# An attention and mixture-of-experts kernel: one more batch of shared blocks inside the attention loop

## Chip, cores and metric

The kernel runs on one core of a Trainium2 chip. The metric is the device time of one execution in microseconds. Its engines are TensorE (PE), VectorE (DVE), ScalarE (ACT), GpSimd (POOL) and SyncE (SP), which here issues most DMAs.

## What is computed

Eight batches of 256 tokens of width 512, all float32. Cut to what matters:

```python
h = layernorm(x)
s = coef * (h @ Wq.T) @ ctx.T                 # 256 x 256 scores per batch
s = where(s < 54th largest of the row, -inf, s)
x = x + softmax(s) @ ctx @ Wo.T
h = layernorm(x)
p = softmax(h @ gate_w.T)                     # 16 experts
w, ids = top_k(p, 6); w = w / w.sum()
x = x + sum_e w_e * swiglu(h, w13[e], w2[e])  # inner width 352, routed
      + swiglu(h, sw13, sw2)                  # shared expert, inner width 704
```

## The kernel before

**Two stages.** The first is a software pipeline over the batches. In `iteration(i)` each engine works on several batches at once: scores and top-k of batch i, attention and output projection of i-1, second norm, transposes and router of i-2, and the places of the routed rows of i-3. The second stage runs the feed-forward in blocks of 128 tokens: first the bridge, a few blocks of the shared expert's first half that are written out one by one while the router's last batches are finished, then about a hundred routed blocks, sorted by expert, in loops, then 16 blocks of the shared expert's second half.

**Shared blocks.** The first half of the shared expert is due for all 16 token tiles. `INSIDE = 4` batches (8 tiles) get it inside the pipeline (`shared_gate_up`, `shared_hidden`, `shared_down` on PE, with `shared_tokens`, `shared_silu`, `shared_hid`, `shared_add` on ACT and DVE), in iterations 2 to 5; the other `FIRST = 8` tiles are the bridge.

**Top-k.** 54 of 256 are found on DVE by `first_round`, `top_round` 1 to 4 and `last_rounds`: two MAX8 and two MATCH_REPLACE8 each, one for each tile of the batch. `masked_probs` then masks the exponents. In `iteration` of DVE these rounds stand between the low parts of the float splits (`lo`: PSUM minus its rounded copy, which ACT's `hi` made before), `residual`, `norm_stats`, `positions` and the router.

**Order.** Every engine's order is written out by hand, and each engine is strictly in order; semaphores tie them. `root1` and `root2` on POOL make the reciprocal root for the norms. `ln2_apply` and `router_exp` on ACT and `router_softmax` to `router_weights` on DVE follow one another for a batch. `ranks(b)` on PE and `positions(b)` on DVE give the row numbers of batch b, and `scatter(b, t)` on POOL sends its rows to `sorted_dram` by six indirect DMAs for each tile.

**Between bridge and routed blocks.** When the last `positions` is through, DVE writes `pad_tab` (`pads_ready`). SP then zeroes one block of rows behind each expert's region (16 DMAs, each with a register load from the table), waits for `tables_ready`, for those pads (`padded`) and for all scatters, and loads the first two sorted blocks. Only then it loads the next expert's weights into `raw`, which must have been split into high and low parts (`next_hi_piece`, `next_lo_piece`, `w_ready`). In PE's bridge, `bridge(n)` is `block_transpose(n + 1)`, `hidden_transpose(n - 1)`, `gate_up(n)`, `down(n - 1)`: the last one already transposes the first sorted block.

## Time and profile before

| | us |
|---|---|
| median of 3 runs | 1179.93 (1176.01 to 1181.35) |
| profiled execution | 1180.43 |
| its span | 1178.8 |
| mean granted TensorE clock | 0.979 |
| busy: PE, DVE, POOL, ACT | 1111.6, 562.6, 574.9, 320.8 |

Times of the trace are microseconds from the start of the span. A row of the order of time has start, duration, engine, line, operation, target and sources, count, and in square brackets the engine's idle time before it with what ended it; rows with a count are several instructions. A row of the lines view has count, busy time, mean in ns, then idle time before the group. A row of the windows view has the stretch, its length, the busy time of PE, weight loads, DVE, ACT and POOL with instruction counts, then the granted clock (1.00 is 2.4 GHz, 0.50 is 1.2 GHz), the share of the DMA engines and GB/s. SPq is SP's queue.

### The profile page before, as it was taken

Reading aid. Unit: us, or ns where it says so; the run is one execution under the profiler, and the core shown is the slowest. Engines: PE = TensorE matmul, PEld = TensorE weight load, DVE = VectorE, ACT = ScalarE, POOL = GpSimd, SP = SyncE. Lnnn points to the kernel's source line nnn. Section 1 sums busy time; section 2 is a strip of 40 time slices with the busy share of each in tenths; the row PEclk is TensorE's granted clock in tenths of the full one; section 3 lists DMA queues with packets and bytes.
Section 4 is the critical chain, followed back from the end, with each engine's and each line's share of the span. In section 5 each row is a group of like instructions: output and inputs, shape, how many; then the busy total and the mean of one; then the engine's idle time right before and its main releaser. Section 6 shows DMA issues by size and latency. Waiting matters only on the chain.

```text
span 1178.8 us, 24621 instructions
## 1 busy us (share of the span) xinstructions
PE 1111.6 (94%) x6782; PEld 1035.8 (88%) x6783; DVE 562.6 (48%) x1442; ACT 320.8 (27%) x597; POOL 574.9 (49%) x368
## 2 busy tenths in 40 slices
PE   5779999868969999999999999999999999999998
PEld 4679999757968999999999999999999999899997
DVE  4877888774635333343433334343333333333333
ACT  3444555423321222222222222222222212222221
POOL 3542456556722765442405315415489888674400
PEclk9999999968989999999999999999999999999999
DMA  8275479667771455244244244243397996997721
GB/s 304 89 267 212 147 249 401 246 247 282 289 275 59 159 190 185 81 155 155 76 160 146 82 154 145 91 146 102 134 254 201 211 232 162 200 184 160 173 89 45
DMA packets 91208, 210.36 MB, mean 178 GB/s; under 512 B 10416, under 2 KB 10416, under 8 KB 88608
## 3 DMA queue, kind: packets, MB, share of 16 engines
q0 software_dynamic: 27024, 83.57, 25.8%
q1 hardware_dynamic: 48880, 98.51, 24.6%
q10 hardware_dynamic: 15264, 27.79, 6.4%
q8 instruction: 19, 0.31, 0.1%
q14 instruction: 21, 0.17, 0.0%
HBM read 113.76 MB, written 96.08 MB: 178 GB/s over the span
## 4 chain that ended last, share of the span: by engine, by line
PE 88%; DVE 4%; issue 3%; DMA 2%; SPq 2%; ACT 1%; POOL 1%; DVEq 0%; ACTq 0%; POOLq 0%
PE ps L768 41%; PE ps L791 22%; PE ps L756 5%; PE ps L778 4%; PE ps L676 3%; PE ps L638 3%; PE ps L715 3%; PE ps L660 2%; PE ps L608 2%; PE ps L741 1%; SPq L544 1%; PE ps L699 1%; DVE tail L1170 1%; DVE slots L1170 1%; SPq L545 1%
## 5 line engine op out<-in xcount | busy, mean ns | idle before, releaser
L768 PE MATMUL ps<-slots,tail 128*128 (+1 forms) x3120 | 534.7, 327 | 0.0
L768 PEld LDWEIGHTS ps<-slots,tail 128*128 128x128 f32 x3120 | 500.6, 190 | 0.0
L791 PE MATMUL ps<-slots,tail 128*128 (+1 forms) x1170 | 288.4, 391 | 1.4 <-DVE tail L1170 1.4
L791 PEld LDWEIGHTS ps<-slots,tail 128*128 128x128 f32 x1170 | 215.6, 188 | 39.1 <-DVE tail L1170 1.7
L942 ACT ACTIVATE tail<-ps 128x512 fp32r<-128x512 f32 (+2 forms) x276 | 140.7, 558 | 294.4 <-PE ps L756 271.6
L1805 POOL CAST slots<-raw 128x4352 fp32r<-128x4352 f32 x16 | 62.9, 3932 | 311.3 <-PE ps L791 245.9
L1170 DVE TENSOR_TENSOR tail<-ps,tail 128x512 fp32r<-128x512 f32 (+2 forms) x276 | 165.5, 638 | 60.8 <-ACT tail L942 60.5
L1476 DVE SCALAR_TENSOR_TENSOR arena<-arena,weight,ps 128x352 f32<-128x352 f32 x106 | 61.5, 580 | 265.6 <-ACT arena L1032 265.6
L1850 POOL DMA_INDIRECT acc<-y_dram,rows_y x96 | 148.8, 1550 | 53.7 <-issue 30.2
L1032 ACT ACTIVATE arena<-ps 128x352 f32<-128x352 f32 x130 | 60.3, 464 | 413.4 <-PE ps L768 413.4
L1807 POOL TENSOR_TENSOR slots<-raw,slots 128x4352 fp32r<-128x4352 f32 x16 | 153.4, 9587 | 1.4
L1488 DVE COPY arena<-ps 128x512 f32<-128x512 f32 x106 | 73.3, 691 | 104.9 <-PE ps L791 104.9
L756 PEld LDWEIGHTS ps<-ident,arena 128*128 128x128 f32 x520 | 63.2, 139 | 34.3 <-issue 10.0
L756 PE MATMUL ps<-ident,arena 128*128 128x128 f32 x520 | 78.7, 274 | 14.6 <-DMA arena<-sorted_dram 9.3
L1733 POOL DMA_INDIRECT sorted_dram<-xn_all,idx x72 | 71.3, 991 | 36.1 <-issue 20.4
L778 PE MATMUL ps<-ident,arena 128*128 128x128 f32 x390 | 64.2, 274 | 0.3 <-DVE arena L1473 0.3
L638 PE MATMUL ps<-slots 128*128 128x256 f32 x384 | 50.1, 290 | 8.2 <-DVE slots L1170 8.2
L676 PE MATMUL ps<-slots,tail 128*128 128x512 f32 x192 | 48.6, 412 | 9.2 <-DVE tail L1170 6.8
L638 PEld LDWEIGHTS ps<-slots 128*128 128x128 f32 x384 | 48.5, 197 | 9.6 <-DVE slots L1170 6.3
L676 PEld LDWEIGHTS ps<-slots,tail 128*128 128x128 f32 x192 | 37.9, 200 | 18.1 <-DVE tail L1170 7.4
L778 PEld LDWEIGHTS ps<-ident,arena 128*128 128x128 f32 x390 | 47.0, 142 | 0.8 <-DVE arena L1473 0.5
L1473 DVE TENSOR_TENSOR arena<-arena,ps 128x352 f32<-128x352 f32 x24 | 12.5, 521 | 59.3 <-ACT arena L1032 59.3
(169 smaller groups left out, 850.4 us busy)
## 6 DMA issues: line engine op xcount, KB each, us to landing
y_dram<-zeros SPq DMA_DIRECT2D x14, 2048.0 KB, 13.7
arena<-sorted_dram SPq DMA_DIRECT2D x106, 264.0 KB, 2.7
y_dram<-arena ACTq DMA_DIRECT2D x106, 256.0 KB, 2.0
raw<-w POOLq DMA_DIRECT2D x14, 1408.0 KB, 6.9
raw<-w POOLq DMA_DIRECT2D x28, 256.0 KB, 7.5
arena<-xn_dram SPq DMA_DIRECT2D x24, 256.0 KB, 3.5
sorted_dram<-zeros SPq DMA_DIRECT2D x17, 264.0 KB, 3.7
acc<-x SPq DMA_DIRECT2D x8, 512.0 KB, 8.7
```

What stands on the lines that cost most here:

```text
L638: mm = pe.matmul(ps_qo[:, j, :], w, a, start=n == 0, stop=n == len(prods) - 1)
L676: mm = pe.matmul(ps_proj[t], o, w, start=n == 0, stop=n == len(prods) - 1)
L756: mm = pe.transpose(ps_bx[:, c, :], xb[j][:, c * P:(c + 1) * P], ident[:, :])
L768: mm = pe.matmul(bank, a[:, c, :], slots[:, bass.ds(off + at, INNER)], start=c == 0 and part == 0 and w == 0, stop=c == KC - 1 and part == 1)
L778: mm = pe.transpose(ps_ht[:, c, :], hid[:, c * P:(c + 1) * P], ident[:, :])
L791: mm = pe.matmul(ps_y[j % 2], a[:, c, :], slots[:, bass.ds(off + at, D)], start=c == 0 and part == 0 and w == 0, stop=c == HC - 1 and part ...
L942: act.activation(dst, src, ACT.Copy).then_inc(done, 1)
L1170: dve.tensor_tensor(dst, src, f32(high), ALU.subtract).then_inc(done, 1)
L1488: dve.tensor_copy(ys[j % 2], ps_y[j % 2]).then_inc(y_taken, 1)
L1733: pool.indirect_dma_start(sorted_dram[:, :], bass.IndirectOffsetOnAxis(idx[:, 2 * b + t, k:k + 1], 0), rows_out[b % XN2S][:, t, :], None). ...
L1807: pool.tensor_tensor(slots[:, at + WSET:at + SLOT], raw[:, :], f32(slots[:, at:at + WSET]), ALU.subtract)\
L1850: pool.indirect_dma_start(acc[:, t, :], None, y_dram[:, :], bass.IndirectOffsetOnAxis(rows_y[:, t, k:k + 1], 0), compute_op=ALU.add)\
```

## The change

- `INSIDE` is 5: the shared blocks of batch 4 run inside iteration 6, and the bridge has 6 blocks.
- From iteration 7 on (`HEAVY`) the orders differ: DVE's `light(i)` does the whole top-k and the mask first, then the residual, all four parts of `positions(i - 3)`, the low part of the next probabilities, the norm's statistics and the router in one piece. PE does `ranks` behind the attention and the first transpose of x2 behind it. ACT takes the probabilities of batch 7 in iteration 7. POOL does six scatters ahead of `root2`.
- The ranks of batches 4 to 6 are written to other PSUM banks.
- In iteration 8 `positions(5)` stands ahead of `tokens_lo(0, 0)`. Behind it POOL does nine scatters of batch 5 before `root2(7)`.
- In the bridge, `ranks(6)`, `logits(7)` and `ranks(7)` come earlier, and the pieces of the weight split follow blocks 2 to 5 instead of 3 to 6.
- SP zeroes 12 pads before the first sorted loads and 4 behind them.

```diff
 ROUTED = TOKENS * TOPK // P + EXPERTS
-INSIDE = 4
+INSIDE = 5
+HEAVY = INSIDE + 2
 FIRST = TILES - INSIDE * TPB
...
 OUT_BEHIND = 4
+EARLY_PADS = 12
 FILLS = BATCH - 1
...
         ps_sht = tokens_in_bank[2][:, 0:HC, :]
-        ps_rank = ps[:, 2, HPAD:HPAD + TPB * EXPERTS].rearrange("p (t e) -> p t e", e=EXPERTS)
-        ps_tot = ps[:, 2, HPAD + TPB * EXPERTS:HPAD + (TPB + 1) * EXPERTS]
+        rank_at = [(2, HPAD)] * (HEAVY - 3) + [(7, HPAD)] * (BATCH - 2 - (HEAVY - 3)) + [(3, 0), (2, HPAD)]
+        ps_rank = [ps[:, bank, at:at + TPB * EXPERTS].rearrange("p (t e) -> p t e", e=EXPERTS) for bank, at in rank_at]
+        ps_tot = [ps[:, bank, at + TPB * EXPERTS:at + (TPB + 1) * EXPERTS] for bank, at in rank_at]
         ps_tab = ps[0:1, 2, 0:3 * ROUTED]
...
             sp.wait_ge(probs_ready, TILES)
+            sp.wait_ge(xn2_stored[(BATCH - 2) % XN2S], 16 * len(range((BATCH - 2) % XN2S, BATCH - 1, XN2S)))
             load_block(2, xn2_v, INSIDE * TPB + 2, 0)
...
             sp.wait_ge(pads_ready, 1)
-            for e in range(EXPERTS):
+            def pad(e):
                 row = sp.value_load(pad_tab[0:1, e:e + 1], min_val=e * REGION, max_val=e * REGION + TOKENS)
                 sp.dma_start(sorted_dram[bass.ds(row, P), :], zeros).then_inc(padded, 16)
+                return row
+
+            for e in range(EARLY_PADS):
+                pad(e)
+
             def row_of(n):
...
             sp.wait_ge(tables_ready, 1)
-            sp.wait_ge(padded, 16 * EXPERTS)
+            sp.wait_ge(padded, 16 * EARLY_PADS)
             sp.wait_ge(y_filled, 16 * 2 * FILLS)
...
                     load_sorted(g * UNROLL + j, j, first=True)
+            for e in range(EARLY_PADS, EXPERTS):
+                row = pad(e)
             sp.wait_ge(w_ready, 1 + READY)
...
                 sp.dma_start(sorted_dram[bass.ds(row + m * P, P), :], zeros).then_inc(spare_padded, 16)
+
+            sp.wait_ge(padded, 16 * EXPERTS)

...
                     pe.wait_ge(x1_ready, TILES)
+                    if n == 1:
+                        pe.wait_ge(rank_taken, BATCH - 1)
                 else:
...
                 reached(pe, rank_taken, b)
-                reached(pe, rexp_ready, b + 1)
-                if inside(b + 1):
-                    reached(pe, sht_lo_ready, 2 * (b + 1) + 1)
+                if b < HEAVY - 3:
+                    reached(pe, rexp_ready, b + 1)
+                    if inside(b + 1):
+                        reached(pe, sht_lo_ready, 2 * (b + 1) + 1)
+                elif b < BATCH - 2:
+                    reached(pe, shid_ready, 2 * INSIDE)
+                elif b == BATCH - 2:
+                    reached(pe, x1_ready, TILES)
                 else:
+                    reached(pe, rexp_ready, b + 1)
                     reached(pe, sy_added, 2 * INSIDE)
...
             def iteration(i):
+                light = i >= HEAVY
                 if within(i - 1):
                     transpose_probs(i - 1)
-                if within(i - 2):
+                if within(i - 2) and not light:
                     transpose_x2(i - 2, 0)
...
                     attend(i - 1)
+                if light:
+                    ranks(i - 3)
+                    transpose_x2(i - 2, 0)
                 if inside(i - 2):
...
                     transpose_x(i + 2)
-                if within(i - 3):
+                if within(i - 3) and not light:
                     ranks(i - 3)
...
             transpose_x2(BATCH - 1, 1)
+            ranks(BATCH - 2)
             block_transpose(2, 0)
+            logits(BATCH - 1)
             gate_up(1, 1, 0)
-            ranks(BATCH - 2)
-            logits(BATCH - 1)
             down(0, 0, 0)
+            ranks(BATCH - 1)
             bridge(2)
-            ranks(BATCH - 1)
             bridge(3)
...
+            def probs_hi(b):
+                reached(act, pt_mm, b + 1)
+                reached(act, o_mm, b)
+                hi(pt[0], ps_pt, pt_hi)
+
             def iteration(i):
-                if within(i - 1):
-                    reached(act, pt_mm, i)
-                    reached(act, o_mm, i - 1)
-                    hi(pt[0], ps_pt, pt_hi)
+                if within(i - 1) and i <= HEAVY:
+                    probs_hi(i - 1)
                 if inside(i - 2):
                     shared_tokens_hi(i - 2, 0)
-                if within(i - 2):
+                if within(i - 2) and i < HEAVY:
                     take_x2(i - 2, 0)
...
                     hi(ot[0], ps_qo, o_hi)
+                if i >= HEAVY:
+                    take_x2(i - 2, 0)
                 if i == 1:
...
                     hi_of_wo_and_coef()
+                if within(i) and i >= HEAVY:
+                    probs_hi(i)
                 if within(i - 1):
...
             tokens_hi(2, 2)
+            router_exp(BATCH - 1)
             gate_silu(1)
-            router_exp(BATCH - 1)
             for n in range(2, FIRST):
...
                 gate_silu(n)
-                if n >= 3 and n < 7:
-                    next_hi_piece(n - 3)
+                next_hi_piece(n - 2)
             act.wait_ge(y_filled, 16 * 2 * FILLS)
...
                     queries_lo(i + 1, 1)
-                if within(i - 1):
+                if within(i - 1) and i < BATCH:
                     lo(pt[1], ps_pt, pt[0], pt_hi, i, pt_lo)
...
                 if i == BATCH:
+                    for part in range(4):
+                        positions(i - 3, part)
                     tokens_lo(0, 0)
...
                     ln1_stats(i + 3)
-                if within(i - 3):
+                if within(i - 3) and (i < HEAVY or i > BATCH):
                     positions(i - 3, 0)
...
                     top_max(i, 6, 1)
-                if within(i - 3):
+                if within(i - 3) and (i < HEAVY or i > BATCH):
                     positions(i - 3, 2)
...
                     masked_probs(i)
-                if within(i - 3):
+                if within(i - 3) and (i < HEAVY or i > BATCH):
                     positions(i - 3, 3)
...
+
+            def router(b):
+                router_max(b)
+                for part in range(3):
+                    router_softmax(b, part)
+                for part in range(3):
+                    router_top(b, part)
+                for part in range(3):
+                    router_weights(b, part)
+
+            def light(i):
+                if i == HEAVY:
+                    if within(i + 1):
+                        queries_lo(i + 1, 1)
+                    lo(pt[1], ps_pt, pt[0], pt_hi, i, pt_lo)
+                    shared_add(i - 3, 1)
+                take_first(i)
+                top_round(i, 1)
+                top_round(i, 2)
+                lo(ot[1], ps_qo, ot[0], o_hi, i, o_lo)
+                top_round(i, 3)
+                top_round(i, 4)
+                last_rounds(i)
+                masked_probs(i)
+                sum_inverse(i)
+                residual(i - 1)
+                for part in range(4):
+                    positions(i - 3, part)
+                lo(pt[1], ps_pt, pt[0], pt_hi, i + 1, pt_lo)
+                norm_stats(i - 1, stats2, mv2, ve2, negm2, ln2_var)
+                router(i - 2)

...
             step.order()
-            for i in range(2, BATCH + 1):
+            for i in range(2, HEAVY):
                 iteration(i)
+            for i in range(HEAVY, BATCH):
+                light(i)
+            iteration(BATCH)
             dve.wait_ge(pt_mm, BATCH)
...
             tokens_lo(2, 2)
+            iteration(BATCH + 1)
             hidden(1)
-            iteration(BATCH + 1)
             add_tile(0, 0, INSIDE * TPB)
...
             step.did(dve.tensor_scalar(nblk1[:, :], nblk[:, :], 1.0, None, ALU.max))
+            next_lo_piece(0)
             front(3, 3)
-            next_lo_piece(0)
+            next_lo_piece(1)
             add_tile(2, 2, INSIDE * TPB + 2)
...
             front(4, 0)
-            next_lo_piece(1)
+            next_lo_piece(2)
             add_tile(3, 3, INSIDE * TPB + 3)
...
             front(5, 1)
-            next_lo_piece(2)
+            next_lo_piece(3)
             add_tile(4, 0, INSIDE * TPB + 4)
-            for n in range(6, FIRST):
-                front(n, n % UNROLL)
-                if n == 6:
-                    next_lo_piece(3)
-                add_tile(n - 1, n - 1, INSIDE * TPB + n - 1)
             half_t = TILES // 2
...
-            def scatter(b, t):
-                if t == 0:
+            def scatter(b, t, first=0, last=TOPK):
+                if t == 0 and first == 0:
                     pool.wait_ge(idx_ready, b + 1)
...
                     step.alone()
-                for k in range(TOPK):
+                for k in range(first, last):
...
+            def light(i):
+                split_ctx_n(i)
+                scatter(i - 3, 0)
+                root2(i - 1)
+                scatter(i - 3, 1)
+
             step.did(pool.memset(ident[:, :], 0.0))
...
                       allow_small_or_imprecise_dtypes=True).then_inc(consts_made, 1)
-            for i in range(-2, BATCH):
+            for i in range(-2, HEAVY):
                 iteration(i)
+            for i in range(HEAVY, BATCH):
+                light(i)

...
             pool.wait_ge(pads_zeroed, 2)
+            scatter(BATCH - 3, 0)
+            scatter(BATCH - 3, 1, 0, 3)
             root2(BATCH - 1)
-
-
-            for b in range(BATCH - 3, BATCH):
+            scatter(BATCH - 3, 1, 3)
+
+
+            for b in range(BATCH - 2, BATCH):
                 for t in range(TPB):
...
```

## Rows read from the trace of the kernel before

**Rows 1.** Waits of PE, 180 to 460: total us, times, longest
```profile
PE ps L756 <- DMA arena<-sorted_dram: 9.3, 1, 9.3
```

**Rows 2.** PE in order of time
```profile
223.45 5.74 PE L676 MATMUL ps<-slots,tail 128*128 128x512 f32 x24 [2.46 <-DVE tail L1170]
...
237.48 1.11 PE L648 MATMUL ps<-ident,arena 128*128 128x128 f32 x4 [3.07 <-DVE arena L1235]
...
262.94 1.11 PE L648 MATMUL ps<-ident,arena 128*128 128x128 f32 x4 [3.99 <-DVE arena L1235]
...
273.29 5.74 PE L676 MATMUL ps<-slots,tail 128*128 128x512 f32 x24 [1.93 <-DVE tail L1170]
...
288.79 0.55 PE L778 MATMUL ps<-ident,arena 128*128 128x128 f32 x3 [0.31 <-DVE arena L1473]
```

**Rows 3.** Windows of 2 us, behind PE's gap of 3.07 us
```profile
236.00:238.00 2.00, 0.52 (x3) 0.52 (x4) 1.93 (x11) 0.00 (x0) 0.00 (x0) 0.50 1.05 402
```

**Rows 4.** Lines, 180 to 460: DVE's operations of shared blocks
```profile
L1170 DVE TENSOR_TENSOR slots<-ps,slots 128x512 fp32r<-128x512 f32 x7 | 4.7, 686 | 5.3 <-ACT slots L942 4.5 <-ACT x L942 0.9
...
L1356 DVE TENSOR_TENSOR acc<-ps,acc 128x512 f32<-128x512 f32 x3 | 2.0, 679 | 0.0
...
L1170 DVE TENSOR_TENSOR sht<-ps,sht 128x384 fp32r<-128x384 f32 x3 | 1.6, 546 | 0.0
...
L1347 DVE TENSOR_TENSOR raw<-raw,ps 128x352 f32<-128x352 f32 x2 | 1.0, 522 | 0.0
```

**Rows 5.** DVE in order of time
```profile
240.13 0.19 DVE L1294 TENSOR_TENSOR xn_all<-rexp,rwrec 128x32 f32<-128x32 f32 x1
...
263.14 0.16 DVE L1260 TENSOR_REDUCE rsum<-rexp 128x2 f32<-128x32 f32 x1
...
265.58 0.19 DVE L1294 TENSOR_TENSOR arena<-rexp,rwrec 128x32 f32<-128x32 f32 x1
...
307.38 0.15 DVE L1577 CAST pad_tab<-posbase 1x16 int32<-1x16 f32 x1
```

**Rows 6.** Lines, DVE, 240.8 to 263: the top-k of batch 7
```profile
L1213 DVE MAX8 top<-arena 128x8 f32<-128x256 f32 x12 | 4.5, 414 | 0.0
L1218 DVE MATCH_REPLACE8 arena<-top,arena 128x256 f32<-128x256 f32 x10 | 4.0, 410 | 0.0
```

**Rows 7.** POOL in order of time: scatters (L1733), memset, root2
```profile
263.97 1.05 POOL L1733 DMA_INDIRECT sorted_dram<-xn_all,idx  x1 [4.27 <-DVE idx L1322]
...
278.97 0.52 POOL L1815 MEMSET raw<- 32x512 f32 x1
281.95 0.72 POOL L1715 TENSOR_TENSOR rstd<-ve,neghalf 128x2 f32<-128x2 f32 x1 [2.46 <-DVE ve L1183]
...
284.70 1.04 POOL L1733 DMA_INDIRECT sorted_dram<-arena,idx  x1 [1.54 <-DVE idx L1322]
...
330.85 0.96 POOL L1733 DMA_INDIRECT sorted_dram<-xn_all,idx  x1 [0.30 <-issue]
```

**Rows 8.** ACT in order of time: ln2_apply and router_exp
```profile
283.27 1.52 ACT L960 ACTIVATE xn_all<-acc,shift,rstd 128x512 f32<-128x512 f32 x2 [3.17 <-POOL shift L1717]
284.70 0.41 ACT L1012 ACTIVATE rexp<-ps,rneg 128x16 f32<-128x16 f32 x2
```

**Rows 9.** The chain that ended last, in order of time: start, us, what
```profile
336.46 2.27 DMA sorted_dram<-zeros
...
344.07 5.71 PE ps L768 x24
...
352.60 3.84 PE ps L768 x24
```

**Rows 10.** SP's queue in order of time: pads, then the next weights
```profile
313.82 22.97 SPq L545 DMA_DIRECT2D sorted_dram<-zeros  x16
...
341.32 0.34 SPq L566 DMA_DIRECT2D raw<-w  x1
```

**Rows 11.** SP's sorted loads (L555), 338 to 365
```profile
DMA to landing us min/median/max: 2.5/2.7/5.4
```

## What I expect of the change, and why

> **What bounds the kernel now.** I read the list of PE's waits first, for the stretch in which the attention ends and the routed blocks begin. PE is busy nearly always outside it, and from the first routed block on it works through a fixed list that the change leaves alone. The longest wait of all is 9.3 us, for the first load of sorted rows [rows 1]. PE's order of time gives the others: gaps of 2.46, 3.07 and 3.99 us [rows 2], all for VectorE, whose top-k of batches 6 and 7 is longer than what PE has to do without shared blocks. The windows view shows what a gap does besides: after the 3.07 us gap the granted clock is 0.50, that is 1.2 GHz [rows 3], while the projection after the 2.46 us gap still took its full-speed 5.74 us.
>
> In all PE stands still for some 28 us between 215 and 343 us. No shared block is saved, only moved: the change can win at most this idle time and what the low clock costs.
>
> **Iteration 6, with two shared blocks.** PE's gap of 2.46 us is filled by the first gate_up. VectorE gets seven more operations in iteration 6 and one in 7: by group, two of 0.69, two of 0.55, two multiplies of about 0.5 and one addition of 0.68 [rows 4], 4.2 us less overlaps of 0.08 each, 3.6 us, and about 1 us of waits for ScalarE and for the second gate_up. Its iteration 6 ended with the router weights at 240.3 [rows 5]; it will end at 244.9. Then it converts the probabilities (0.6) and stands at the addition of the second shared half: PE can start that `shared_down` only at 244.8 and needs 2.3 us. The addition ends at 247.7.
>
> **Iteration 7, top-k in one piece.** MAX8 and MATCH_REPLACE8 are 0.41 us each [rows 6]; a round of two and two is 1.44 us by the starts of neighbouring rounds. The first round (1.6), two rounds (2.9), a wait of 0.7 for ScalarE's exponents, the conversion of the attention output (1.2), two rounds, the last ones (5.0 together) and the mask (1.1) end at 260.2; the last probability was masked at 262.9, so attention's own input is 2.7 us early. Inverse and residual (1.6) and all four parts of `positions(4)` (1.7) follow: the rows of batch 4 are known at 263.7. This is just when its first scatter started before, 263.97 [rows 7].
>
> **GpSimd's new order.** This is the term that I take for the largest. GpSimd did `root2(6)` ahead of the scatters of batch 4; now six scatters stand before it. Twelve took 263.97 to 278.97 at the least, 1.26 us each [rows 7], six are 7.4 us: `root2(6)`, 0.95 us, ends at 272.2 though its variance is there at about 268. Queued behind it are ScalarE's two normalizations and `router_exp(5)`, 1.52 and 0.41 us [rows 8], behind that exponent VectorE's `router(5)`, 2.6 us from the sum (263.14) to the weights (265.58) [rows 5], and behind that, on the same engine, the conversion (1.2) that the last projection waits for. So ScalarE is through at 274.2, VectorE at 276.9 and at 278.1. PE meanwhile stands at `ranks(5)`, with a transpose of x2 and the first bridge transpose behind it; after some 6 us of idleness they run at the low clock, and the projection starts at 279 instead of 273.29 [rows 2].
>
> GpSimd goes on without a gap: the other six scatters of batch 4 to 279.6, a memset (0.6), nine scatters of batch 5 (11.4) to 291.6, `root2(7)` to 292.6. The variance that it needs is ready at 289.4 by the projection's new end, so three more us are lost here. Then again ScalarE (1.95) and `router(6)` (2.6), which stands ahead of `hidden(0)` on VectorE (0.6): the transpose of the first hidden block, at 288.79 [rows 2], comes at 297.9, **9.1 us later**. PE's own work would have had it there at about 294, so the extra blocks' PE time is not what costs.
>
> That wait is 3.9 us, of the length of the 3.99 us gap, which did bring the low clock. From the chain of waits, what a restart at that clock costs: gate_up took 5.71 us instead of 3.84 [rows 9], 1.9, with the transposes 2.9. I take 2.5, as some of the stretch is logits, and 0.2 for the logits' new place. Bounds: 0 and 2.9.
>
> **Bridge and pads.** The table of pads is written at 307.38, 18.6 us after that transpose [rows 2, 5]; all that lies between stays on the path, so now at 319.3. SyncE used to reach the pads late, behind the load of block 7, at 312.85; with six blocks the table is the later of the two: SyncE starts 319.4, 6.6 us later. Sixteen pads took 22.97 us, 1.51 each [rows 10]; twelve stand ahead of the first sorted load now, 6.0 us less. The last pad still needs its 2.27 us to land and the load its own [rows 9], so the first sorted rows come **0.5 us later** than at 342.3. The two blocks that the bridge lost, 13.4 us of PE, turn into waiting: PE is done at about 331 and idles for 12 us. The scatters don't decide: 36 of them ran from 284.70 to 331.8 [rows 7]; they now run from 280.2, with `root2` in between, to 328.5 and have some 9 us to land before the twelfth pad at 337.
>
> **Behind the first sorted load.** The fourth piece of expert 0's split now comes behind gate_up(5), that is behind the stall, and ends when PE asks for it (0.1 us). SyncE may load the next weights only after it: at 10.4 us behind the stall's end instead of 1 us before it (341.32 [rows 10]). The third sorted load follows these 2.2 MB and the four last pads, issued some 13.9 us after the stall's end, and PE wants it at 16.2. The nearest row is the landing time of the sorted loads, 2.5 to 5.4 us [rows 11]; the 5.4 is the one that was issued beside the same weights. By 5.4 it lands at 19.3 and PE waits 3.1 us; by 2.5 it waits 0.2. The weights' own drain, from 341.32 to the DMA's quiet at 350.9 in the windows view, puts it at 20. I take 3.4, bounds 0.2 and 3.8.
> The Trainium skill's page DMA: Bandwidth & Descriptors (Queues, rings and completion order) says that descriptors of one queue are consumed in ring order and that the completion count lands only after every earlier write of the same engine. By it the load waits for all of the weights, 3.7 us at PE; the 5.4 us landing agrees, and without that rule the term would be 0.2.
>
> **Sum.** +0.5 +0.1 +3.4 = +4.0 us on the profiled execution, 1180.43 us (span 1178.8 and 1.6 around it), which lies 0.5 above the median of the runs shown: 1184.4.
>
> **The rivals.**
> A, the forecast: all of it, 1184.4; with the clock kept, the third load landing early or GpSimd's chain a little shorter, 1180 to 1187. Chance 0.50.
> B, GpSimd's order is harmless: positions(4) lies so much later, or the variances so much earlier than I make them, that `root2` doesn't wait behind scatters. Then `router(5)` is through at 273.9, the last projection starts at 276, `hidden(0)`'s transpose at 292.6, 3.8 late without a low clock. The table of pads comes at 311.2, the pads begin 1.5 us before the old time, and the sorted rows come 7.4 us earlier, also by the scatters. If the third load is hidden as well, 1173.0; with it, 1176.5. For it speaks that VectorE's times here are a sum over some hundred operations, so that a few us of shift are easily hidden in it; against it that GpSimd's queue is in order and 7.4 us stand in it where I find 4.5 us of slack at most. Chance 0.22.
> C, slower: the third sorted load. If the wait there is over some 3 us, the length of the shortest gap that was followed by 0.50 [rows 2, 3], PE restarts at the low clock and pays 2.9 more, as in the chain of waits: 1180.4 +0.5 +0.1 +3.8 +2.9 = 1187.7. It decides from 3.1 us of wait on. For it: the weights hold the queue for 9.5 us. Against: the gap of 2.46 did nothing, and the load may slip ahead. Chance 0.28.
> The change does what it says in each of them; that the moved work isn't moved is no case.
>
> **How the numbers follow.** The likeliest is A, 1184.4, its own range 1180 to 1187. What the clock and its measurement can tell from no change is about 0.5%, 5.9 us: below 1174.0 is faster, above 1185.8 slower. B gives faster 0.13 and same 0.09; A gives slower 0.12, same 0.36, faster 0.02; C gives slower 0.25 and same 0.03. In all faster 0.15, same 0.48, slower 0.37. Leaving out a tenth at each end, the range is 1173 to 1189.
>
> **What would show it.** (1) On GpSimd six scatters before each `root2`, and `root2(6)` starting when the sixth ends, near 271, not with the variance. (2) PE waiting at `ranks(5)` for VectorE some 6 us, the last projection at 279. (3) The first hidden transpose near 298. (4) Twelve pads from 319.4, the first sorted load landing near 343, PE idle before it for about 12 us. (5) A second, short wait of PE for a sorted load at the third routed block, with the weights' load just before it in SyncE's queue. Wrong would be: `root2` ahead of its ScalarE and VectorE users with nobody waiting; the scatters or the tables ending last before the routed blocks; VectorE's iteration 6 growing by much more or less than 4.6 us, as all later times hang on it.

## The result, and the profile after

| | median of the runs | range | profiled execution | its span |
|---|---|---|---|---|
| before | 1180.04 us (4 runs) | 1176.01 to 1181.35 | 1180.43 us | 1178.8 us |
| after | 1190.52 us (4 runs) | 1188.41 to 1194.15 | 1188.41 us | 1186.8 us |

The ratio is 1.0096, interval 1.0066 to 1.0125: 10.5 us slower, where 4.0 were forecast (1184.4 us, range 1173 to 1189). Nine more runs of the changed kernel gave 1188.78 us (ratio 1.0069, 1.0046 to 1.0092).

PE is busy 1114.5 us instead of 1111.6. The waits of PE after, same stretch as [rows 1] (engine, line, waited for: us in total, times, longest):
```profile
PE ps L769 <- DMA arena<-sorted_dram: 16.7, 2, 12.3
PE ps L826 <- DVE arena L1326: 5.9, 1, 5.9
PE ps L791 <- DVE arena L1538: 3.6, 1, 3.6
PE ps L689 <- DVE tail L1202: 3.3, 1, 3.3
```
The wait for sorted rows grew from 9.3 to 12.3 and there is a second one. The attention's old gaps of 3.07 and 3.99 us [rows 2] made room for two at other places, 5.9 and 3.6.

**A point to measure from.** The start of a program varies: the code up to iteration 5 is the same in both kernels, yet the same transpose in it, PE's first work on tile 1 of batch 3's hidden block, starts at 211.83 in before's profiled execution and at 207.26 in the changed one's:
```profile
207.26 0.49 PE L741 MATMUL ps<-ident,raw 128*128 128x128 f32 x3
```
Over 13 traced executions it lies between 205.84 and 214.62. So I give times of traces below as **behind the common point**, the time less that transpose's start: span 1178.8 − 211.83 = 966.97 for before, 1186.8 − 207.26 = 979.54 for after, 12.6 us more. (The profiled execution of after happened to start 4.6 us early, so its span grew by 8.0 alone.)

PE after, in order of time (start, us, engine, line, operation, [idle before <- releaser]), to hold against [rows 2, 9]:
```profile
249.21 7.34 PE L689 MATMUL ps<-slots,tail 128*128 128x512 f32 x24 [3.29 <-DVE tail L1202]
...
272.94 0.20 PE L826 MATMUL ps<-sel,upper 128*128 128x16 bf16 x1 [5.92 <-DVE arena L1326]
...
274.91 6.86 PE L689 MATMUL ps<-slots,tail 128*128 128x512 f32 x24
...
294.57 0.90 PE L791 MATMUL ps<-ident,arena 128*128 128x128 f32 x3 [3.64 <-DVE arena L1538]
...
308.96 0.49 PE L791 MATMUL ps<-ident,arena 128*128 128x128 f32 x3
...
342.96 1.11 PE L769 MATMUL ps<-ident,arena 128*128 128x128 f32 x4 [12.30 <-DMA arena<-sorted_dram]
...
364.11 1.12 PE L769 MATMUL ps<-ident,arena 128*128 128x128 f32 x4 [4.42 <-DMA arena<-sorted_dram]
365.02 0.85 PE L791 MATMUL ps<-ident,arena 128*128 128x128 f32 x3
365.52 5.90 PE L781 MATMUL ps<-slots,tail 128*128 x24
```
The four marks of the prediction, behind the common point: the last projection (274.91) at 67.65, 6.2 later than before; the first hidden transpose (294.57) at 87.31, 10.35 later; the first sorted rows (342.96) at 135.70, 5.2 later; the third routed block (364.11) at 156.85, again 10.35 later (before: 358.33 − 211.83 = 146.50). Behind its wait the granted clock is 0.50, and its transposes and gate_up take 2.5 us longer than before (gate_up 5.90 us instead of 4.08). 5.2 + 5.1 + 2.5 = 12.8; the remaining blocks take 0.2 less.

GpSimd (POOL) after, in order of time, the answer to [rows 7]: the sixth scatter, root2(6), root2(7), and the first scatters of batches 5 (behind the memset), 6 and 7 and the last one of all:
```profile
259.86 1.00 POOL L1797 DMA_INDIRECT sorted_dram<-xn_all,idx  x1 [5.77 <-DVE idx L1354]
...
266.26 0.97 POOL L1797 DMA_INDIRECT sorted_dram<-xn_all,idx  x1 [0.30 <-issue]
267.26 0.73 POOL L1779 TENSOR_TENSOR rstd<-ve,neghalf 128x2 f32<-128x2 f32 x1
...
277.15 0.96 POOL L1797 DMA_INDIRECT sorted_dram<-arena,idx  x1 [0.81 <-POOL raw L1887]
...
288.30 0.72 POOL L1779 TENSOR_TENSOR rstd<-ve,neghalf 128x2 f32<-128x2 f32 x1
...
302.31 0.96 POOL L1797 DMA_INDIRECT sorted_dram<-xn_all,idx  x1 [9.29 <-DVE idx L1354]
...
318.46 0.96 POOL L1797 DMA_INDIRECT sorted_dram<-xn_all,idx  x1 [1.29 <-DVE idx L1354]
...
333.17 0.96 POOL L1797 DMA_INDIRECT sorted_dram<-xn_all,idx  x1 [0.30 <-issue]
```
Both root2 start the moment the scatter ahead of them is through, with no wait of their own. VectorE had their variances ready earlier, and then stood for the exponent that hangs on them:
```profile
263.06 0.32 DVE L1215 TENSOR_SCALAR ve<-mv 128x2 f32<-128x2 f32 x1
270.24 0.18 DVE L1292 TENSOR_REDUCE rsum<-rexp 128x2 f32<-128x32 f32 x1 [6.86 <-ACT rexp L1038]
...
284.37 0.16 DVE L1215 TENSOR_SCALAR ve<-mv 128x2 f32<-128x2 f32 x1
291.28 0.18 DVE L1292 TENSOR_REDUCE rsum<-rexp 128x2 f32<-128x32 f32 x1 [6.20 <-ACT rexp L1038]
...
317.57 0.15 DVE L1645 CAST pad_tab<-posbase 1x16 int32<-1x16 f32 x1
```
4.2 us for the first variance (263.06 to 267.26), 3.9 for the second. The end of the chain of waits after (start, us, what), where [rows 9] had 2.27 for the last pad:
```profile
334.88 4.50 DMA sorted_dram<-zeros
...
340.22 2.70 DMA arena<-sorted_dram
342.96 1.11 PE ps L769 x4
...
353.42 0.35 SPq L577
...
357.33 6.74 DMA arena<-sorted_dram
364.11 1.12 PE ps L769 x4
```
The twelfth pad lands in 4.50 us; the third sorted load, behind the next weights (from 353.42), in 6.74.

### The profile page after: what moved, and what is told of

Same layout as the page of the kernel before. It is cut to its first block, busy times and chain, and to the rows that moved or that the text cites. A ratio compares the mean times of both kernels' runs of the same rounds, so it can differ in the third digit from the quotient of the medians.

```text
span 1186.8 us, 24607 instructions
## 1 busy us (share of the span) xinstructions
PE 1114.5 (94%) x6774; PEld 1038.9 (88%) x6775; DVE 561.6 (47%) x1442; ACT 326.0 (27%) x601; POOL 573.5 (48%) x368
## 4 chain that ended last, share of the span: by engine, by line
PE 86%; issue 3%; DMA 3%; DVE 3%; POOL 2%; SPq 1%; ACT 1%; DVEq 0%; ACTq 0%; POOLq 0%
PE ps L781 40%; PE ps L806 21%; PE ps L769 5%; PE ps L651 4%; PE ps L791 3%; PE ps L689 3%; PE ps L728 3%; POOL sorted_dram L1797 2%; PE ps L621 2%; PE ps L754 2%; PE ps L673 1%; PE ps L712 1%; SPq L548 1%; DMA arena<-sorted_dram 1%; DVE slots L1202 1%
## 5 line engine op out<-in xcount | busy, mean ns | idle before, releaser
L781 PE MATMUL ps<-slots,tail 128*128 (+1 forms) x3072 | 528.9, 328 | 0.2 <-DVE slots L1577 0.2
L781 PEld LDWEIGHTS ps<-slots,tail 128*128 128x128 f32 x3072 | 495.4, 191 | 0.4 <-issue 0.4
L806 PE MATMUL ps<-slots,tail 128*128 (+1 forms) x1152 | 284.0, 391 | 2.7 <-DVE tail L1202 2.7
L806 PEld LDWEIGHTS ps<-slots,tail 128*128 128x128 f32 x1152 | 212.4, 188 | 39.9 <-DVE tail L1202 2.8
L1058 ACT ACTIVATE arena<-ps 128x352 f32<-128x352 f32 x128 | 59.4, 464 | 410.2 <-PE ps L781 410.2
L689 PEld LDWEIGHTS ps<-slots,tail 128*128 128x128 f32 x192 | 37.7, 198 | 13.9 <-DVE tail L1202 3.5
L968 ACT ACTIVATE slots<-ps 128x512 fp32r<-128x512 f32 x42 | 24.2, 596 | 63.0 <-PE ps L651 41.4
```

The costliest lines, as they stand in the source:

```text
L689: mm = pe.matmul(ps_proj[t], o, w, start=n == 0, stop=n == len(prods) - 1)
L781: mm = pe.matmul(bank, a[:, c, :], slots[:, bass.ds(off + at, INNER)], start=c == 0 and part == 0 and w == 0, stop=c == KC - 1 and part == 1)
L806: mm = pe.matmul(ps_y[j % 2], a[:, c, :], slots[:, bass.ds(off + at, D)], start=c == 0 and part == 0 and w == 0, stop=c == HC - 1 and part ...
L968: act.activation(dst, src, ACT.Copy).then_inc(done, 1)
```

## The experiments

Each kernel with its median, its ratio to before (before's medians beside them were 1179.3 to 1181.5 us, so two kernels are best compared by their ratios), and its trace behind the common point, which differs by 2.2 us between two traces of one kernel (979.5 and 977.3 for the changed one).

| kernel | median us | ratio, interval | trace behind the point |
|---|---|---|---|
| before | 1180.0 | | 966.97 |
| changed, again (e0) | 1188.78 | 1.0069, 1.0046 to 1.0092 | 977.3 |
| e1_root_first | 1183.55 | 1.0033, 1.0008 to 1.0057 | 974.3 |
| e7_root6_first | 1191.37 | 1.0086, 1.0058 to 1.0114 | 982.0 |
| e8_root7_first | 1187.14 | 1.0040, 1.0017 to 1.0062 | 971.4 |
| e2_weights_late | 1184.56 | 1.0031, 1.0008 to 1.0054 | 972.2 |
| e3_both | 1182.02 | 1.0007, 0.9990 to 1.0024 | 968.8 |
| e4_pads16 | 1194.22 | 1.0102, 1.0065 to 1.0140 | 978.0 |
| e10_five_inside_old_order | 1186.25 | 1.0056, 1.0034 to 1.0078 | 970.4 |
| e11_queue_mended | 1178.46 | 0.9976, 0.9953 to 0.9998 | 963.5 |
| e14_four_all | 1174.34 | 0.9951, 0.9930 to 0.9972 | 961.4 |
| e15_four_queue_mended | 1171.41 | 0.9917, 0.9886 to 0.9948 | 957.7 |

**The changed kernel once more.**

> The changed kernel as it is, once more, so that it has as many timed runs as its variants. The stretch up to the transposes of the shared hidden block (3,1) is the same code in all kernels here, yet it ended between 205.8 and 214.5 us in the profiles so far. What comes behind it took 967.0 us in the kernel before and 979.5 in the changed one. Expected: again 978 to 981 us behind that point, and a median of 1189 to 1192 us.

The same picture: first sorted rows at 134.8, a third-load wait of 4.62 us, and behind it gate_up at 5.82.

**GpSimd's order.** My theory: root2 behind scatters is the largest loss. The rival: it costs nothing, because the path runs elsewhere.
```diff
                 split_ctx_n(i)
+                root2(i - 1)
                 scatter(i - 3, 0)
-                root2(i - 1)
                 scatter(i - 3, 1)
...
+            root2(BATCH - 1)
             scatter(BATCH - 3, 0)
-            scatter(BATCH - 3, 1, 0, 3)
-            root2(BATCH - 1)
-            scatter(BATCH - 3, 1, 3)
+            scatter(BATCH - 3, 1)
```

> The changed kernel with one thing undone: GpSimd makes root2 ahead of the scatters again, in iteration 7 (before six scatters of batch 4) and behind the loop (before nine scatters of batch 5). Theory Q (the queue): root2(6) comes 4 us earlier, router(5) and the last projection with it, root2(7) some 7.8 us earlier, the first hidden transpose about 8 us earlier and at the high clock, PE's wait at ranks(5) shrinks from 5.9 to about 2 us; then the scatters of batch 7 are what ends last, and the first sorted rows come some 8 us earlier: 1182 to 1184 us. Rival D (VectorE's top-k in one piece is what makes everything late): the roots move but the projection and the sorted rows by less than 2 us: 1188 or more.

1183.55 us. The wait at the ranks fell from 5.92 to 2.06 us, the first hidden transpose came at 81.15, 6.2 earlier. But the sorted rows came only 2.45 earlier, 133.25: a new wait appeared at the transpose of bridge block 2, with the low clock behind it (gate_up 5.75 us):
```profile
298.27 1.11 PE L769 MATMUL ps<-ident,arena 128*128 128x128 f32 x4 [4.85 <-DMA arena<-xn_dram]
```
SyncE's queue in the same kernel (start, us, operation) shows the load of block 2 behind expert 0's weights; it landed 11.0 us after its issue at 287.20:
```profile
285.08 0.33 SPq L535 DMA_DIRECT2D raw<-w  x1
285.45 1.62 SPq L513 DMA_DIRECT2D raw<-w  x3
287.20 4.40 SPq L526 DMA_DIRECT2D arena<-xn_dram  x2
```
Behind the point this trace is 5.3 and 3.1 us shorter than the two of the changed kernel.

**Which of the two root2.** The first and the second half of that diff alone.

> The changed kernel with root2(6) alone ahead of the twelve scatters of batch 4; root2(7) stays behind nine scatters of batch 5. Theory (GpSimd's queue is one line without a gap, and root2(7) is what the stall hangs on): the wait of PE at ranks(5) shrinks from 5.9 to about 2 us, but the scatters now start only behind root2(6), some 4 us later, so root2(7), behind all 21 of them, starts at 84 to 85 us behind the common point instead of 81.0, and the first hidden transpose comes at 90 to 91 instead of 87.3: the kernel is 2 to 4 us slower than the changed one. Rival (each root2 costs for itself, root2(6) the larger share): the hidden transpose comes 3 to 6 us earlier, near 82 to 84, and the kernel is at about 1185.

> The changed kernel with root2(7) alone ahead of all scatters of batch 5; root2(6) stays behind six scatters of batch 4. Theory: the wait at ranks(5) stays near 5.9 us, root2(7) starts as soon as its variance is written, 77.1 us behind the common point instead of 81.0, and the first hidden transpose comes 3.5 to 4 us earlier, at 83.3 to 83.8; with the scatters of batch 5 that much later the scatters of batches 6 and 7 must not be later, as GpSimd waited 9.3 us for them. Median 1185 to 1187. Rival (each root2 costs for itself, root2(6) the larger share): the hidden transpose is 0 to 1 us earlier.

With root2(6) alone in front, the ranks wait 2.26 us, yet root2(7) starts at 299.67 − 214.40 = 85.3 and the first hidden transpose comes at 91.5, 4.2 later than in the changed kernel. Its trace is 2.5 to 4.7 us longer than the two of the changed kernel; its median, 1191.37, ratio 1.0086, can't be told from the changed kernel's. (start, us; POOL and PE of this kernel)
```profile
299.67 0.72 POOL L1779 TENSOR_TENSOR rstd<-ve,neghalf 128x2 f32<-128x2 f32 x1
...
305.94 0.90 PE L791 MATMUL ps<-ident,arena 128*128 128x128 f32 x3 [3.18 <-DVE arena L1538]
```
With root2(7) alone in front, it waits for its variance and nothing else, as before the change:
```profile
291.13 0.72 POOL L1779 TENSOR_TENSOR rstd<-ve,neghalf 128x2 f32<-128x2 f32 x1 [7.88 <-DVE ve L1215]
...
297.48 0.55 PE L791 MATMUL ps<-ident,arena 128*128 128x128 f32 x3 [1.36 <-DVE arena L1538]
```
and the hidden transpose comes at 83.25, 4.1 earlier, though the ranks still wait 5.93 us. So the 5.9 us wait that looks largest is hardly on the path by itself: what sets the stall's end is the queue of 21 scatters ahead of root2(7). And the next hidden transpose follows 10.07 us later instead of 14.39: PE was idle for 1.36 us in place of 3.64, and the clock is 1.00 behind it. The windows of the changed kernel and of this one behind that transpose:
```profile
300.00:304.00 4.00, 4.00 (x15) 4.00 (x16) 2.86 (x20) 1.72 (x3) 1.39 (x2) 0.50 0.04 16
```
```profile
300.00:302.00 2.00, 2.00 (x16) 2.00 (x16) 1.93 (x10) 1.61 (x4) 1.39 (x3) 1.00 1.08 425
```
The low clock behind that wait is worth 4.3 us, not the 2.5 + 0.2 that I took. The table of pads comes 8.3 earlier, at 102.0, the sorted rows only 5.3: in this kernel the last scatter, not a pad, ends last before the first sorted load:
```profile
338.14 2.73 DMA sorted_dram<-xn_all,idx
...
341.80 2.77 DMA arena<-sorted_dram
```
From the last scatter's issue to the first sorted load's it takes 3.66 us here, and 7.05 in the changed kernel (333.17 to 340.22). So the changed kernel has some 3 us of slack at the scatters, where I counted 9 between their end and the twelfth pad.

**The next weights in SyncE's queue.** The edit, cut to what matters:
```diff
+            sp.wait_ge(padded, 16 * EXPERTS)
...
+            with sp.Fori(FIRST_ROUTED + 1, FIRST_ROUTED + 2) as g:
+                load_group(g)
             sp.wait_ge(w_ready, 1 + READY)
             sp.dma_start(raw[:, 0:W13], w13_v[:, 1, :]).then_inc(set2_in, 16)
...
-            with sp.Fori(FIRST_ROUTED + 1, FIRST_SPARE) as g:
+            with sp.Fori(FIRST_ROUTED + 2, FIRST_SPARE) as g:
```

> The changed kernel with SyncE's load of expert 1's weights behind the second pair of sorted loads instead of ahead of it; all else is as changed. Theory W: PE's wait of 4.4 us at the third routed block goes, and with it the restart at the low clock (2.5 us): 1183 to 1184 us. Rival: the weights are then late for GpSimd or SyncE's queue, and the wait only moves: 1189 or more.

The wait is gone:
```profile
364.30 0.60 PE L772 MATMUL ps<-ident,arena 128*128 128x128 f32 x4
```
Behind the point the trace is 7.4 us shorter than the first one of the changed kernel (979.54 − 972.16) and 5.2 shorter than the second. The median fell by 4 to 6 us. Here the mechanism of rival C is seen in full: wait plus low clock. In all seven traces with a third-load wait (4.26 to 4.87 us) the gate_up behind it took 5.16 to 5.90 us instead of 4.1.

> Both edits of the last two runs at once. If Q and W are independent their gains add up: about 1190.5 - 7 - 7 = 1176 us, below the kernel before by 4. If the sorted rows wait for the scatters anyway, Q gives less than half: 1180 or more.

1182.02, the same as before the change (1.0007). The hidden transpose is early (80.4 behind the point), but block 2 waits 5.14 us. The reason that I gave for a small gain was another one, that the sorted rows wait for the scatters: here too a pad lands last before them (331.62, 4.07 us). In the traces the two edits together give 8.6 to 10.8 us and leave 1.8 us over before.

**How much the new orders do beside the fifth block.** The kernel before with a fifth block inside, its orders of iteration 7 and of GpSimd, and its sixteen pads otherwise kept; the pieces of the weight split follow blocks 2 to 5. Cut to its first lines:
```diff
-INSIDE = 4
+INSIDE = 5
...
```

> The kernel before with only the shared blocks of batch 4 moved into iteration 6 (six bridge blocks, the split pieces behind blocks 2 to 5, the one added wait on a stored batch); every engine keeps its old order, 16 pads ahead of the first sorted load. Theory: VectorE's iteration 6 is some 4.6 us longer and the router and scatters with it, so the first sorted rows come 1 to 3 us later than before; the third sorted load stands behind the weights here too, 5 us of wait and 2.5 of low clock: 1187 to 1190 us. Rival (the new order of iteration 7 is the cause of the loss): 1178 to 1182 us.

970.4 behind the point, 3.4 us more than before, and a ratio of 1.0056: the fifth block costs time without the new orders, so the rival, that the new order of iteration 7 is the cause of the loss, is not the whole of it. Nothing is lost before the sorted rows (130.68, before 130.48; PE idles 19.22 us ahead of them), and all of it at the third sorted load, with its wait and the low clock:
```profile
345.13 1.12 PE L757 MATMUL ps<-ident,arena 128*128 128x128 f32 x4 [19.22 <-DMA arena<-sorted_dram]
...
365.46 0.66 PE L757 MATMUL ps<-ident,arena 128*128 128x128 f32 x4 [4.59 <-DMA arena<-sorted_dram]
366.35 5.52 PE L769 MATMUL ps<-slots,tail 128*128 x24
```
By the gate_up of the seventh routed block 4.9 us are lost (181.1 behind the point, before 176.2, the changed kernel 187.8); 1.5 of them come back by the end, 1.2 of these in PE's short waits between 640 and 900 behind the point, which differ by as much between the two traces of the changed kernel (3.8 and 2.3 us; before 3.1, here 1.9). The other 7 to 9 us of the changed kernel's traces are its new orders (by the medians 2.5 to 4.3, so their size is less sure than their sign).

**Twelve pads or sixteen.**

> The changed kernel with all 16 pads ahead of the first sorted loads again. It tells what ends last there: if it is the pads, four more cost 4 x 1.5 = 6 us until the first sorted rows land (theory P), and the weights' load behind the rows is not freed by it, as it waits for the split: behind the common point 985 us, median 1195 or so. If the scatters of batch 7, which go on until 334 us and land some us later, end last (theory S), it costs 6 us less the distance to them, 1 to 4 us.

All sixteen ahead of the first sorted load: the rows come at 138.1, 2.4 to 3.3 us later than in the two traces of the changed kernel, not the 6.0 of four pads' issues. At the end the trace, 978.0, lies between those two and not at 985, and the median can't be told from the changed kernel's: from the first sorted rows to the third routed block it now takes 19.7 us instead of 21.2 and 21.4. Its last pad lands in 2.07 us:
```profile
347.16 2.07 DMA sorted_dram<-zeros
```
The landing of the last pad ahead of the first load, against how long before its issue the last scatter was issued: before 2.27 us (5.6 us), this kernel 2.07 (6.7); the changed one 4.50 (1.7), again 4.08 (1.5), e1 3.94 (1.7), e2 4.23 (1.6), e3 4.07 (1.5), e7 4.11 (1.8). In these traces a pad issued close behind GpSimd's train of scatters takes some 2 us more. Of this kernel and the second trace of the changed one: 5.0 us more from the first to the last pad's issue (20.95 to 15.97), 2.0 less for the landing. That 2.0 of the 5.0 us which twelve pads save are given back there is shown by these rows; that the scatters' writes are the cause goes by their neighbourhood alone.

**The queue mended.** e3_both, with block 2's load ahead of expert 0's weights:
```diff
+            sp.wait_ge(probs_ready, TILES)
...
+            load_block(2, xn2_v, INSIDE * TPB + 2, 0)
             sp.wait_ge(pads_zeroed, 2)
             sp.dma_start(raw[:, 0:W13], w13_v[:, 0, :]).then_inc(set1_in, 16)
             load_down(raw[:, W13:WSET], w2_v, 0, set1_in)
-            sp.wait_ge(probs_ready, TILES)
...
-            load_block(2, xn2_v, INSIDE * TPB + 2, 0)
```

> The changed kernel with root2 ahead of the scatters, the next weights behind the second pair of sorted loads, and the load of bridge block 2 ahead of expert 0's weights instead of behind them. With the first two edits alone PE waited 5.1 us for that block, at a gap that brought the low clock. Theory: this wait and its low clock go (7 us of PE), the places of batches 6 and 7 are known so much earlier, but GpSimd's scatters then run nearly without a gap, and the first sorted rows come only some 3 us earlier than with two edits: 965 to 967 us behind the common point (968.8 with two edits), median 1178 to 1180. Rival: the loads are all moved around one another and the wait turns up elsewhere: 968 or more.

963.5 behind the point. Block 2 and the third sorted load keep nobody waiting; from the first hidden transpose on one long wait is left, 15.46 us for the sorted rows, which come at 127.83. The chain there is GpSimd's scatters to the end:
```profile
328.13 0.30 issue
328.44 2.91 DMA sorted_dram<-xn_all,idx
```
So with five blocks inside PE's bridge is shorter than the scatters, and mending the queue can win no more there; the forecast had the scatters end well before the pads.

**The other orders without the fifth block.** The kernel before with four inside, and: twelve of the sixteen pads ahead of the sorted load, four at a time between the loads of blocks 6 and 7; the ranks and places of batches 5 and 7 earlier; the next weights late as in e2; two scatters of batch 5 ahead of root2(7). GpSimd's part of it:
```diff
+            scatter(BATCH - 3, 0, 0, 2)
             root2(BATCH - 1)
-            for b in range(BATCH - 3, BATCH):
...
+            scatter(BATCH - 3, 0, 2)
+            scatter(BATCH - 3, 1)
+            for b in range(BATCH - 2, BATCH):
```

> The kernel before, with four batches inside and its own order in iterations 6 and 7, and only those parts of the change that shorten what ends last before the routed blocks: 12 pads ahead and 4 behind (with the loads of blocks 6 and 7 between the pads), ranks of 5, 6 and 7 and the places of 5 and 7 earlier, logits(7) earlier, the next weights behind the second pair of sorted loads, two scatters of batch 5 ahead of root2(7). Theory (the way from the last router to the first sorted rows is the bound, not PE's bridge): the first sorted rows come 6 to 8 us earlier, PE's wait of 9.3 us shrinks to 1 or 2 and its restart at the low clock (2.9 us) goes: 957 to 961 us behind the common point, median 1169 to 1173 us, faster than both kernels. Rival (the bound is PE and VectorE in iterations 6 and 7): at least 965 us, 1177 or more.

1174.34, ratio 0.9951, faster than both, though a little outside the range that I had expected (961.4 behind the point for 957 to 961). From the transpose of block 2 on PE runs without a wait through the first sorted rows, whose load is issued at 335.15, 124.0 behind the point and 3.8 earlier than before (not 6 to 8), and which PE takes at 339.05; the longest wait behind the attention is the 3.07 us for block 2 itself:
```profile
292.72 1.12 PE L773 MATMUL ps<-ident,arena 128*128 128x128 f32 x4 [3.07 <-DMA arena<-xn_dram]
...
339.05 0.60 PE L773 MATMUL ps<-ident,arena 128*128 128x128 f32 x4
```
The next forecast reads this trace wrongly in one place: 345.71, which it takes for the first sorted rows, is the second sorted block. With the 2.7 us that such a load takes, the first one had some 1.2 us of slack, not 7.

> e14_four_all with one edit: SyncE issues the load of bridge block 2 ahead of expert 0's weights, as in e11_queue_mended. In e14's trace the transpose of block 2 waits 3.07 us for that load, the clock is 0.50 behind it (the next gate_up 5.70 us instead of 4.08), and PE then runs without a wait through the first sorted rows, whose load is issued at 335.15 and wanted at 345.71, so some 7 us of slack are there. Theory (the load's place in the queue makes the wait, and the wait the low clock): both go, 3.07 + 1.62 + about 1 for logits, 5 to 6 us earlier: 955.5 to 956.5 us behind the common point instead of 961.4, median about 1169. Rival (the load is late for its own sake, or the weights, now later, make the first routed split late): the wait stays or moves on, and the time is within 2 us of e14's.

1171.41, 0.9917 of before. The wait is gone, but behind the 1.78 us wait at the hidden transpose gate_up still takes 5.54 us, so the clock's part stayed and the trace gained 3.7 us, not 5 to 6. The low clock was not made by the wait for block 2 alone:
```profile
288.12 0.55 PE L795 MATMUL ps<-ident,arena 128*128 128x128 f32 x3 [1.78 <-DVE arena L1498]
...
293.23 5.54 PE L785 MATMUL ps<-slots,tail 128*128 128x352 f32 x24
```
Its windows (PE, PEld, DVE, ACT and POOL busy, granted clock, DMA share, GB/s) have 0.50, 1.2 GHz, there:
```profile
292.00:294.00 2.00, 2.00 (x10) 2.00 (x10) 0.49 (x4) 0.00 (x0) 1.70 (x2) 0.50 1.05 414
```

## Why the prediction was right and wrong

Times behind the common point, the prediction's own taken off by 211.83.

**Right.** Iteration 6 of VectorE: router weights forecast at 33.1, measured 32.7 (239.95). The first scatter of batch 4: 51.9, measured 52.6. root2(6) behind six scatters: 59.4 at its start, measured 60.0. The ranks' wait "some 6 us": 5.92. The last projection: 67.2, measured 67.65. root2(7): 79.8, measured 81.0, 3.9 us behind its variance (by the forecast's own starts, 291.6 and 289.4, it was to be 2.2). The hidden transpose: 86.1, measured 87.3. Rival B is excluded by the hidden transpose, and by e1, e7 and e8.

**Right by luck.** PE's idleness ahead of the sorted rows, 12.30 us for "about 12": PE was through 4.2 us later than forecast (123.4 for 119.2) and the rows came 4.7 later.

**Wrong, four terms.** The order of events was as forecast up to the hidden transpose; what failed is the size of three terms behind it, and a fourth that was left at nothing.
1. *"I take 2.5 ... and 0.2 for the logits' new place. Bounds: 0 and 2.9."* From the hidden transpose to the table of pads it took 23.0 us (294.57 to 317.57) instead of 18.6: 4.4. e8, in which the low clock stayed away, gives 4.3 for it. I priced gate_up and transposes by the chain and took something off for the logits, which stand between them at the same clock: 3.43 us against 1.96 at full speed. Missed: 1.7. With 1.2 of the transpose itself the table was 2.8 late.
2. *"The last pad still needs its 2.27 us to land"*: 4.50, as the twelve pads now end within 2 us of the last scatter. Missed: 2.2, of which 0.7 came back, as the pads' issues took 1.45 us each. And *"The scatters don't decide ... to 328.5"*: that took GpSimd to run without a gap; it waited 9.29 us for the places of batch 6, since these hang on the hidden transpose's stall, and its last scatter ended at 126.9 instead of 116.7. e8 shows 3 us of slack left there, e11 none. Together with 1 the first sorted rows came 5.2 late and not 0.5.
3. *The landing bounds, "2.5 to 5.4 us [rows 11]"*: 6.74. The load of 5.4 us was issued at 346.09, 4.8 us behind those weights (341.32), this one 3.9 us behind them (353.42 to 357.33); counted from the weights' issue both end after the same time, 10.2 and 10.7 us. The prediction had this second way too ("puts it at 20", bound 3.8) but took 9.6 us for it, and 3.4 for the wait. The wait was 4.42, above the bound, and PE's two blocks ahead of it took 0.5 longer than the 16.2 that I gave them, most of it at the second, where PE waits for the fourth piece of the split and starts gate_up 0.4 us later than before. Missed: 1.6. The Trainium skill (DMA: Bandwidth & Descriptors, Queues, rings and completion order) says that each DMA engine consumes the descriptors of a ring in their order, which the prediction weighed. The traces agree: the last piece of the weights is issued at 354.77 and lands 8.3 us later, at 363.1, the load behind it at 364.07; with the weights behind the loads, in e2, the wait is 0.
4. *The low clock behind that wait*, which I gave to rival C from 3.1 us on and left out of the forecast at a wait of 3.4: 2.5 us. That was inconsistent, as my own wait was already above C's threshold. The threshold itself is not in the rows either: "the shortest gap that was followed by 0.50" is not 3.07, as the kernel before has a clock of 0.50 at 284 to 286, behind waits of 1.93 and 0.58 us:
```profile
284.00:286.00 2.00, 2.00 (x8) 2.00 (x8) 0.72 (x4) 1.98 (x5) 1.04 (x1) 0.50 0.97 376
```

1.2 + 1.7 + 2.2 − 0.7 = 4.4 of the 4.7 at the sorted rows, 1.6 and 2.5 behind: 8.8 us missed behind the common point by these terms, and 8.6 by the whole, 12.6 measured for 4.0. The medians differ by 10.5 and, over the later runs, by some 8; which of the two is nearer is open within their intervals, as the start alone varies by more.

The forecast took GpSimd's order for the largest term. It is one of two of like size: e1 gives it 5 to 7 us of median and 3.1 to 5.3 us of trace, e2 gives the next weights' place 4 to 6 and 5.2 to 7.4. At the first hidden transpose the two halves of GpSimd's order do not add: 4.2 later and 4.1 earlier by themselves, 6.2 earlier together. root2(6) costs the 5.9 us wait that one sees, and moving it alone makes the trace longer; root2(7) costs a wait of 3.6 and is worth 4.1 plus 4.3 of clock until the table of pads, of which 5.3 arrive at the sorted rows.

**Left open.** I didn't try the low clock of the first stall apart from its wait in the changed kernel, nor a kernel with five blocks and all places early. The times behind the common point leave out the start: it lies at 210.8 to 211.8 in the three traces with four batches inside and at 205.8 to 214.6 in the ten with five, and whether the change moves it on the average is not shown. The traces don't show either what decides on the low clock behind a short wait.

## What to carry to other kernels

Where a queue serves two consumers, a small operation that others wait for and a train of long ones, count the whole train up to the *last* small operation: clearing the first one alone can move the loss, as e7 shows. After forecasting a new wait, put the low clock behind it into the sum if waits of that length were followed by it in the traces at hand (here all seven of 4.3 to 4.9 us), with every kind of matmul in the stretch. And when a stage that fed its successor is cut short, look at what had been running beside it: here two bridge blocks hid pads, scatters and loads. Moving them with the old orders kept cost time (e10, 1.0056), and with the queue mended four inside were faster than five (e15 0.9917, e11 0.9976), though those two differ in other orders as well.

## What I had not expected of the hardware

- The same start code takes 205.84 to 214.62 us to the common point over 13 executions; comparing spans of single profiles would have misjudged most of these kernels.
- A load of one block lands in 2.5 to 2.8 us with a free queue, in 6.74 behind the next weights and in 11.0 behind expert 0's weights in e1.
- A pad of zeros lands in 2.1 to 2.3 us alone and in 3.9 to 4.5 behind the train of indirect scatters.
- The length of one wait didn't tell whether the clock falls: behind PE's wait of 1.78 us in e15 it was 0.50, behind 1.36 in e8 and behind 2.46 before the change [rows 2] it was not. Every wait of over 3 us that is named here had it.
